# Empty rows written in bulk, expert stages written out, and another split of work in the attention across heads

## What was changed

Empty rows are no longer written behind the last rows once those are known. All of `rows_in` is filled with them instead, in four chunks of 1024 rows of every expert, from the buffer `XI`: at the start of the kernel for the first expert stage, and between the fetches of the attention across heads for the second. A send waits for its chunk. The loops of the expert stages are written out, their table numbers are read half a round ahead, and the first four tiles' weights are issued before the wait for the sends. In the attention across heads, GpSimd's additions of the experts' results (groups 2 to 7) become three matmuls with the identity and a copy by ScalarE; the scale and offset steps before the power, and the "plus one", go to VectorE; the sums of the exponentials come from the exponentials' own sum output in place of a VectorE reduction; and the first two steps of the choice of experts go behind the attention's work in their slot, with the first tile's statistics a slot earlier. The last group's `route_keep` goes behind its sends in the first attention.

```diff
+        def empty_rows(sp, ph, c):
+            places = rows_in.rearrange("(e r) w -> e r w", r=REGION)
+            chunk = P * STEP
+            for e in range(0, NE, 6):
+                sp.dma_start(places[e:e + 6, c * chunk:(c + 1) * chunk, :].rearrange("e (p a) w -> p e (a w)", p=P),
+                             XI[:, :, :].rearrange("p a w -> p (a w)").unsqueeze(1).broadcast_to([P, 6, STEP * ROW_W])
+                             ).then_inc(f_empty[c], 16)
...
         def ffn_consts_sp(sp):
...
-            sp.dma_start(rows_in[DUMMY:DUMMY + P, :], PAD[:, :]).then_inc(f_dummy, 16)
+            for c in range(GROUPS // 2):
+                empty_rows(sp, 0, c)
...
         def route_send(pool, n, par, rows):
+            if rows[0] == (0, 0):
+                emptied(pool, n // GROUPS, n % GROUPS // 2)
...
-        def over_rows(eng, body, head=None):
-            rounds = ROW_TILES // STEP
-            now.update(head(0) if head else {})
-            for j in range(STEP):
-                body(j, j, True)
-            with eng.Fori(1, rounds - 1) as i:
-                now.update(head(STEP * i) if head else {})
-                for u in range(STEP):
-                    body(STEP * i + u, u, False)
...
+        def over_rows(body, read=None, back=READ_AT):
+            if read:
+                read(0)
+            for j in range(ROW_TILES):
+                if read and j % STEP == back:
+                    read(j // STEP + 1)
+                body(j, j % STEP)
...
         def experts_sp(sp, ph):
-            pad_rows(sp, ph, 0)
...
+            def load(j, u):
+                sent_before(sp, ph, j, STEP)
+                if j == STEP_FIRST:
+                    for i in range(STEP_FIRST):
+                        load_weights(i, i)
+                    emptied(sp, ph, GROUPS // 2 - 1)
+                    for par in range(2):
+                        sp.wait_ge(r_scat[par], 16 * GT * GROUPS * (ph + 1))
+                    for i in range(STEP_FIRST):
+                        load_rows(i, i)
+                if j >= STEP_FIRST:
+                    load_rows(j, u)
+                    load_weights(j, u)
...
                 fetch(sp, ph, g, 0)
                 if ph == 0:
                     fetch(sp, ph, g, 1)
+                    if 1 <= g <= GROUPS // 2:
+                        sp.wait_ge(f_refill, 2)
+                        empty_rows(sp, 1, g - 1)
...
         def experts_pool(pool, ph):
...
+            if ph == 0:
+                for i in range(STEP):
+                    pool.wait_ge(f_ys[i], 16 * (ROW_TILES // STEP))
+                pool.memset(XI[:, :, :], 0.0).then_inc(f_refill, 1)
...
         def attb_pool(pool):
-                    if 2 <= g + 2 < GROUPS:
-                        combine(pool, 0, g + 2, g % 2)
...
         def attb_pe(pe):
+                pe.wait_ge(f_yc[0][m % 2], (m - m % 2) * 16 + 32)
+                wait(pe, b_wv, T - 1)
+                for i, rows in enumerate((y[:, 0], y[:, 1], tiles_at(X, GT * m, GT))):
+                    mm = pe.matmul(psY2, IDF[:, :], rows, start=(i == 0), stop=(i == 2))
+                mm.then_inc(f_gather, 1)
...
+                if s % GT == 3 and 2 <= g + 3 < GROUPS:
+                    gather(g + 3, T)
...
         def attb_act(act):
                 for h in range(H):
-                    a = act.activation(EX[s % 2][:, h, :], ATT[:, s % 2, h, :], ACT.Exp, bias=AMX[:, s % 2, h:h + 1])
+                    a = act.activation(EX[s % 2][:, h, :], ATT[:, s % 2, h, :], ACT.Exp, bias=AMX[:, s % 2, h:h + 1],
+                                       accum_out=ASUM[:, s % 2, h:h + 1])
...
         def attb_dve(dve):
-                if s % GT == 2 and routed(g - 2):
-                    route_top(dve, GROUPS + g - 2, 0)
...
-                    dve.tensor_reduce(ASUM[:, :], EX[V % 2], AX.X, ALU.add).then_inc(b_red2, 1)
...
-                if s % GT == 2 and routed(g - 2):
-                    route_top(dve, GROUPS + g - 2, 1)
...
                 if s % GT == 2 and routed(g - 2):
-                    for i in range(2, 6):
+                    for i in range(6):
                         route_top(dve, GROUPS + g - 2, i)
```

More of the change, by code:

```diff
@@ L49 @@
 STEP = 8
+READ_AT = 4
+STEP_FIRST = 4
 ROW_TILES = STEP * -(-((2 * TOKENS - NE) // P + NE) // STEP)
@@ L69, in sem @@
             return ctx.enter_context(nc.semaphore(name))
+        GROUPS = TILES // GT
         X = sb("X", [P, TILES, D])
@@ L157, in hybrid_layer @@
         XI = sb("XI", [P, STEP, ROW_W])
-        XI_I, XG_I, PAD_I = (x.bitcast(I32) for x in (XI[:, :, :], XG[:, :, :, :, :], PAD[:, :]))
+        XI_I, XG_I = (x.bitcast(I32) for x in (XI[:, :, :], XG[:, :, :, :, :]))
         XIT = sb("XIT", [D, 2, P])
@@ L173, in hybrid_layer @@
         f_const = sem("f_const")
-        f_dummy = sem("f_dummy")
+        f_empty = [sem(f"f_empty{i}") for i in range(GROUPS // 2)]
+        f_refill = sem("f_refill")
         f_stat = sem("f_stat")
@@ L186, in hybrid_layer @@
         r_more = sem("r_more")
+        f_gather = sem("f_gather")
+        f_eps = sem("f_eps")
+        r_eps = sem("r_eps")
+        bf_pow = sem("bf_pow")
+        br_pow = sem("br_pow")
         r_xg = sem("r_xg")
@@ L248, in hybrid_layer @@
         PROD2 = [x.rearrange("p (g h d) -> p g h d", g=H, h=H) for x in (weights[:, 16 * FF:20 * FF], spent_qs)]
-        ASUM = sb("ASUM", [P, H])
+        ASUM = sb("ASUM", [P, 2, H])
         ARS = sb("ARS", [P, 2, H])
@@ L296, in hybrid_layer @@
         psP, psF, psS = banks[0:2], banks[2], banks[4:6]
+        psY2 = psS[1][:, :].rearrange("p (t d) -> p t d", t=GT)
         EX = [banks[i][:, 0:H * H].rearrange("p (h g) -> p h g", h=H) for i in (3, 6)]
@@ L387, in ffn_consts_pool @@
             pool.memset(ONER[:, :], 1.0).then_inc(f_const, 1)
-            pool.memset(PAD[:, :], 0.0).then_inc(f_const, 1)
+            pool.memset(XI[:, :, :], 0.0).then_inc(f_const, 1)
             pool.iota(IOTA_E[:, :], pattern=[[1, NE]], base=0, channel_multiplier=0,
@@ L401, in ffn_consts_pool, with emptied @@
                                pattern=[[1, P]], channel_multiplier=-1).then_inc(f_const, 1)
-            pool.iota(PAD_I[:, D + 1:D + 2], pattern=[[0, 1]], base=NOWHERE, channel_multiplier=0).then_inc(f_const, 1)
+            pool.iota(XI_I[:, :, D + 1], pattern=[[0, STEP]], base=NOWHERE, channel_multiplier=0).then_inc(f_const, 1)
+        def empty_rows(sp, ph, c):
[5 more added lines that the diff above has]
+                             ).then_inc(f_empty[c], 16)
+            if c == GROUPS // 2 - 1:
+                sp.dma_start(places[:, TOKENS:REGION, :].rearrange("e p w -> p e w")[:, 0:NE],
+                             XI[:, 0:1, :].broadcast_to([P, NE, ROW_W])).then_inc(f_empty[c], 16)
+                if ph == 0:
+                    sp.dma_start(rows_in[DUMMY:DUMMY + P, :], XI[:, 0, :]).then_inc(f_empty[c], 16)
+        def emptied(eng, ph, c):
+            last = c == GROUPS // 2 - 1
+            eng.wait_ge(f_empty[c], 16 * ((4 + last) * (ph + 1) + last))
         def ffn_consts_sp(sp):
@@ L444, in group_deviation, with add_eps, power, group_power @@
             deviation(pool, n, MEAN[:, group, :], RSD[:, group], SHIFT[:, group], f_var, f_pow, f_rstd)
+        def add_eps(dve, n, stats, var_done, done):
+            dve.wait_ge(var_done, n + 1)
+            dve.tensor_scalar(stats[:, :, 0], stats[:, :, 0], -1.0, None, ALU.mult)
+            dve.tensor_scalar(stats[:, :, 1], stats[:, :, 1], EPS, None, ALU.add).then_inc(done, 1)
+        def power(pool, n, stats, rsd, shift, eps_done, power_done, done):
+            pool.wait_ge(eps_done, n - GROUPS + 1)
+            pool.tensor_tensor(rsd, stats[:, :, 1], NHALF[:, :], ALU.pow).then_inc(power_done, 1)
+            pool.wait_ge(power_done, n - GROUPS + 1)
+            pool.tensor_tensor(shift, stats[:, :, 0], rsd, ALU.mult).then_inc(done, 1)
+        def group_power(pool, n, par):
+            group = slice(par * GT, (par + 1) * GT)
+            power(pool, n, MEAN[:, group, :], RSD[:, group], SHIFT[:, group], f_eps, bf_pow, f_rstd)
+        def route_power(pool, n):
+            wait(pool, r_xg, n)
+            wait(pool, r_xadd, n)
+            power(pool, n, MEG, RSG[:, :], SHG[:, :], r_eps, br_pow, r_rstd)
         def route_stats(dve, n, T0, i):
@@ L587, in route_rows, with keep_more @@
                 dve.tensor_copy(POS[:, par, :, :], POSF[:, :, :]).then_inc(r_pos, 1)
[L589 to L593, removed]
+        def keep_more(dve, n):
+            wait(dve, r_xadd, n)
+            dve.wait_ge(r_rstd, n + 1)
+            dve.tensor_scalar(RSG1[:, :], RSG[:, :], 1.0, None, ALU.add).then_inc(r_more, 1)
         def keep_scaled(act, n, T0):
@@ L654, in read @@
             def read(j0):
-                eng.load(regs, table[0:1, bass.ds(j0, count)])
+                eng.load(regs, table[0:1, j0:j0 + count])
                 return [eng.snap(r, min_val=0, max_val=most) for r in regs]
             return read
```

(145 more changed lines are left out.)

9 lines of the change are left out of this document (removed).

## What the kernel has to compute

```python
def attn_b(x):                                  # per token: a 16 x 16 attention of its heads
    q = rope(x @ Wq + bq)
    k, v = split((x @ Wdown + bdown) @ Wup + bup)   # k = rope(k)
    att = softmax(einsum('bthd,btgd->bthg', q, k) / sqrt(8))
    return einsum('bthg,btgd->bthd', att, v).reshape(B, T, D) @ Wout + bout

def ffn(x):                                     # 24 experts, the best 2 of each token
    val, idx = top_k(x @ gate_w + gate_b, 2)
    gates = softmax(val)
    h = gelu(x @ w1[e] + b1[e])                 # 128 -> 512
    return x + sum over the 2 experts of gates * (h @ w2[e] + b2[e])

x = x + attn_a(norm(x));  x = x + ffn(norm(x))
x = x + attn_b(norm(x));  x = x + ffn(norm(x))
```

## Where the time went without the edit

| what | value |
|---|---|
| median of 3 runs | 1251.51 us |
| the profiled execution, its own time | 1248.78 us |
| its span in the profile | 1247.0 us |
| mean granted TensorE clock | 0.909 |
| busy: PE, DVE, ACT, POOL | 1003.7, 743.5, 699.2, 756.8 us |
| moved by DMA | 100.41 MB |

### Its profile

The page is one execution under the profiler, slowest core; times in us unless marked ns, Lnnn a source line. Parts: engine busy times, 40 slices in busy tenths (PEclk is TensorE's granted clock), DMA queues, the critical chain, the costliest instruction groups (busy, mean ns, idle before and its releaser), DMA issues.

```text
span 1247.0 us, 29913 instructions
## 1 busy us (share of the span) xinstructions
PE 1003.7 (80%) x9560; PEld 786.0 (63%) x9561; DVE 743.5 (60%) x2063; ACT 699.2 (56%) x2111; POOL 756.8 (61%) x1120
## 2 busy tenths in 40 slices
PE   2799988989889942999995798988889715999990
PEld 0455555555555532999994576766667615999990
DVE  1477787787788741444443586887777642444444
ACT  1377777777777730555552566665564422555550
POOL 6754456757566332655554886898876562556561
PEclk9999999999999975999997699987897957999995
DMA  7200000000000007666673000000000036666657
GB/s 244 96 2 2 2 8 12 13 9 19 8 12 20 14 20 155 171 191 197 188 195 107 18 18 18 25 12 18 14 18 10 22 69 156 194 191 196 189 166 202
DMA packets 97455, 100.41 MB, mean 81 GB/s; under 512 B 13504, under 2 KB 67448, under 8 KB 97222
## 3 DMA queue, kind: packets, MB, share of 16 engines
q1 hardware_dynamic: 79942, 78.41, 22.6%
q0 software_dynamic: 9728, 16.95, 4.3%
q10 hardware_dynamic: 7680, 3.70, 1.5%
HBM read 76.72 MB, written 25.41 MB: 82 GB/s over the span
## 4 chain that ended last, share of the span: by engine, by line
PE 47%; POOL 18%; issue 14%; DVE 11%; ACT 5%; DMA 3%; POOLq 1%; SPq 0%; ACTq 0%; DVEq 0%
PE bank L954 9%; POOL rows_out L753 7%; PE bank L798 6%; PE bank L809 5%; PE bank L1335 3%; PE bank L1296 3%; PE bank L1256 3%; POOL rows_in L616 3%; PE bank L1251 2%; DVE NMP L1491 2%; PE bank L1277 2%; POOL SETTLE L752 2%; PE bank L936 1%; ACT bank L1013 1%; DMA PT<-rows_out 1%
## 5 line engine op out<-in xcount | busy, mean ns | idle before, releaser
L774 ACT ACTIVATE QT<-bank,B 128x128 f32<-128x128 f32 x704 | 201.5, 368 | 200.5 <-PE bank L798 200.4
L753 POOL DMA_INDIRECT rows_out<-Y,XI x176 | 174.7, 993 | 90.4 <-POOL SETTLE L752 76.2
L1434 ACT ACTIVATE PT<-bank 128x512 f32<-128x512 f32 x320 | 187.7, 602 | 65.8 <-PE bank L1277 65.5
L798 PE MATMUL bank<-XIT,PT 128*128 128x128 f32 x1408 | 191.0, 280 | 6.9 <-issue 6.7
L809 PE MATMUL bank<-W,QT 128*128 x1408 | 186.6, 276 | 1.3 <-ACT QT L774 1.3
L895 POOL TENSOR_TENSOR PT<-PT 128x512 f32<-128x512 f32 x128 | 157.5, 1263 | 42.4 <-ACT PT L997 42.2
L798 PEld LDWEIGHTS bank<-XIT,PT 128*128 128x128 f32 x1408 | 174.5, 195 | 10.1 <-issue 9.6
L809 PEld LDWEIGHTS bank<-W,QT 128*128 128x128 f32 x1408 | 171.5, 192 | 1.9 <-issue 1.9
L616 POOL DMA_INDIRECT rows_in<-XG,POS x128 | 127.1, 993 | 46.4 <-issue 34.8
L1296 PE MATMUL bank<-KT,QT 48*128 48x384 bf16 (+3 forms) x512 | 123.0, 312 | 5.2 <-DVE NMP L1487 2.1
L1489 DVE TENSOR_REDUCE PX<-bank 128x4 f32<-128x512 f32 x128 | 88.1, 691 | 63.5 <-PE bank L1277 62.7
(11 more groups left out here) (197 smaller groups left out, 2052.2 us busy)
## 6 DMA issues: line engine op xcount, KB each, us to landing
PT<-in_w_dram SPq DMA_DIRECT2D x176, 256.0 KB
XI<-rows_in SPq DMA_DIRECT2D x176, 65.0 KB
W<-in_w2pack_dram SPq DMA_DIRECT2D x4, 1536.0 KB, 13.0
PT<-rows_out SPq DMA_DIRECT2D x24, 256.0 KB, 3.5
rows_out<-Y,XI POOLq DMA_INDIRECT x176, 3.4
X<-in_h_dram SPq DMA_DIRECT2D x8, 256.0 KB, 5.0
rows_in<-XG,POS POOLq DMA_INDIRECT x128, 2.3
PT<-rows_out ACTq DMA_DIRECT2D x8, 256.0 KB, 6.0
```

The lines of the kernel that those rows point to most:

```text
L753: pool.indirect_dma_start(out=rows_out, out_offset=bass.IndirectOffsetOnAxis(ap=XI_I[:, u, D + 1:D + 2], axis=0), in_=Y[:, u % 4, :], in_o ...
L774: a = act.activation(HT[:, u % 2, c, :], psH[u % 2][:, c * P:(c + 1) * P], ACT.Gelu, bias=B1[:, bass.ds(e * FC + c, 1)])
L798: mm = pe.matmul(psH[u % 2][:, c * P:(c + 1) * P], W1[:, u, c * P:(c + 1) * P], XIT[:, u % 2, :], start=True, stop=True)
L1434: act.activation(PT[:, m % PT_SLOTS, :], psB[m % 2][:, :], ACT.Exp, scale=float(D) ** -0.5).then_inc(exp_done, 1)
```

## A guess before measuring

Expert-stage starts, group cadence in the attention across heads and empty-row transfers were to decide: 1251.5 - 16 - 10 - 15 + 15 = 1225.5, plus 5 for ScalarE's sums, 1230 us; 1198 to 1275 in 8 of 10 cases.

## On the chip

New time over old: 1.0358, so slower.

The changed kernel is slower: 1292.07 us (median of 10 runs, 1286.77 to 1302.19) against 1250.49 us (10 runs). The ratio is 1.0358, with a 95% interval of 1.032 to 1.0395. The ratio is formed from undisturbed runs alone and is not exactly that of the two medians given here, which is 1.0333, or 41.6 us; 1.0358 is 45 us on 1250. The profiled execution has a span of 1293.2 us and a mean granted clock of 0.892 (before 1247.0 us and 0.909).

A forecast was written before the change was run, and what follows sets the result against it.

The forecast's parts named there:

- the sum output: Attention across heads: sums on 512 exponentials on ScalarE, called without a price; 5 us added to the total for them.
- The sum for this stage: Attention across heads: 3 us gained per group, over five groups, 15 us in all.
- the last routing send: Before the second expert stage: said to end at 1028.64 us, with the tensor engine's first weights at 1043.22.
- The additions on the tensor engine: Attention across heads: the gather, three products of 512 columns, costs 3 us for each of six groups.
- The choice of experts behind the attention's work: Attention across heads: most of VectorE's wait for the logits goes, some 5 us per group of four tiles.
- The refills: Attention across heads: 33 us each at 387 GB/s, 34.5 with its fetch; about 15 us lost by the fourth late group.
- The way to slower that the forecast named: Refills: at 296 GB/s one with its fetch takes 45 us, four 42 us more; end at 1272; slower overall 0.23.
- earlier starts: Expert stages: empty rows written before and four weight tiles loaded ahead save 8 us per stage, 16 in all.
- the removed loops: Expert stages: written-out stages save loop turns, about 5 us each, 10 us in all.

## Looking back

### Why the prediction was wrong

**The main cause.** The kernel became slower because the sums of the exponentials were taken from ScalarE's own sum output. This adds an accumulator read of 186 ns to each of 512 exponentials, partly beside the next exponential. The 16 exponentials of a tile then take 4.6 us in place of 3.1, and the tensor engine's wait for a copy that ScalarE makes behind them rose from 11.5 to 40.2 us. With the VectorE reduction put back in place of the sum output, and nothing else changed, the kernel took 1251.21 us (ratio 1.0023) in place of 1292.07 (1.0358), 42 us less; the kernel before with only this output added was 3.1% slower, 39 us. What it saved, a VectorE reduction of 0.42 us a tile, was 13.4 us of work on an engine that had waited 32.8 us for the gate's logits alone.

**The step that failed.** The prediction said the sum output was "without a price here", and added 5 us for it. The measured term is about 40 us, eight times as much, and enough to turn a gain into a loss. The profile before could have bounded it. Its chain of waits alone would not: the exponentials were only 5.6% of it in this stage, some 16 us. But behind them, in 23 of the slots, ScalarE waited for the tensor engine before its next copy, 27.8 us in all. Longer exponentials use up this slack first, and what goes beyond it makes the tensor engine wait. An estimate from these numbers: at 0.1 us for each of 512 exponentials ScalarE has 51 us more to do, and with 28 us of slack taken off 23 us of it still reach the tensor engine. In the changed kernel 10.7 us of that wait were left and the exponentials were 29.4% of the chain. A term without a price should have widened the range to some 50 us, instead of entering as a small constant.

The sum for this stage had two smaller faults. Its 5 us gained and 3 us lost per group leave 2 us and not the 3 that entered. And the last routing send does not end at 1028.64 us: that is the last but one, and the last runs from 1028.94 to 1029.90.

**The additions on the tensor engine.** The forecast charged 3 us for each of six groups, the time of the products that gather a group's rows. Measured, with the additions given back to GpSimd on top of a late refill and a VectorE reduction, the kernel fell from 0.9879 to 0.9637 of before: 30 us, 5 us a group. The products did take their 2.8 us. The rest came behind them. ScalarE starts the next exponentials only after it has copied the gathered rows, and over the six groups it waited 29.5 us for them. The tensor engine then waits for ScalarE in its turn (1.7 us), and runs the next two halves of sums at half clock (3.71 and 3.55 us, in place of 1.98). How the remaining 2 us or so of the 5 divide between these was not measured apart; one or two slow halves in a group were there before the change too.

**The choice of experts behind the attention's work.** Right, and in size too: forecast at most of some 5 us a group for six groups. Put back in its old place, on top of a late refill and a VectorE reduction, it cost 26 us, and VectorE's wait for the logits rose from 7.0 to 38.6 us.

**The refills.** The forecast had about 15 us lost to the fetches behind them, and 33 us for a refill at 387 GB/s. The rate came out at 387 to 389 GB/s, and issuing each refill one fetch later gained 18 us. How the time is lost differed. The forecast had one late group and then a pace set by the transfers; the trace has one wait of 17.8 us and none after, since a group of tiles took 41 to 48 us there, longer than a refill. Even in the fastest run (reduction and additions back, refills late), where SyncE's refills followed one another at 35 us, only one fetch behind a refill was waited for, and for 3.3 us. The way to slower that the forecast named, writes at 296 GB/s, did not occur; the loss had another source.

**The expert stages.** The forecast had 16 us from earlier starts and 10 from the removed loops. From the start of the last send to the first matmul of an expert stage, the second stage went from 12.7 to 6.2 us; in the first, the time from the start of the last send to the first scatter fell from 21.1 to 13.6 us. That is 14 us. From its first scatter to its last, the first stage went from 171.4 to 168.6 us: the written-out loops gave some 3 us there and about 2 in the second stage (8.4 us gained there in all, less 6.5), half of the forecast.

**The sum, rebuilt from runs.** Starts and loops -19, choice of experts -26, additions +30, refills +18, sum output +42 give +45 us; measured were +3.6%, 45 us on 1250. Three of these terms (+42, +18, +30) are steps from the changed kernel to the fastest run, one after the other, so they leave -45 us by themselves. What is tested is that the starts and loops and the choice of experts, -45 together, fill this. The other moves (the steps before the power and the first tile's statistics on VectorE, the last group's `route_keep`) had no run of their own; together they come to about nothing. With intervals of 3 to 6 us either side on each run, the closeness is partly luck.

### What to carry to other kernels

An output that "comes free" with an instruction may be a second instruction; before moving work onto it, count how often it is issued, and look how long its engine waits behind that work: what goes beyond this slack, the chain of waits pays. A relieved engine gains nothing if the relief goes to the engines that the chain runs through: here GpSimd's wait before its products went from 42 to 142 us. When a change bundles several moves, price each by itself: the whole was 3.6% slower, and the same change with two moves taken back and one a fetch later was 3.6% faster. The order of transfers on one queue is part of the schedule too: issuing a large write one small read later was worth 18 us.

### What the runs showed of the hardware

The sum output of an activation is an instruction of its own in the trace, ACTIVATION_READ_ACCUMULATOR, with 186 ns for one value per partition. Consecutive exponentials of 16 elements started 0.29 us apart with it; without it 16 of them took 3.1 us, 0.20 us each. About half of it is hidden beside the next exponential: it adds 0.09 us of its 0.19.

Writes of empty rows from on-chip memory to device memory, 51 MB in pieces of 4160 contiguous bytes, ran at 387 to 389 GB/s at full use of the transfer engines, beside an attention that was not slowed by them.

TensorE's granted clock fell after short pauses. In the run with the reduction on VectorE and the refills late, the engine was busy for 2.8 of the 5 us after a gather, with single pauses of 0.4 and 1.7 us, at a granted clock of 1.00. From 816 to 826 us the granted clock was 0.56, and 16 records of the sums took 3.71 us, the level of 1.2 GHz, in place of 1.98 us at 2.4 GHz. The mean granted clock over the whole span was 0.892 in the changed kernel, 0.909 in the kernel before and 0.932 in the fastest run.
